# The six pairs of four neighbouring fields in three blocks instead of four with empty halves, and a new order of work

**Profiler page.** The page is one execution under the profiler, slowest core; times in us unless marked ns, Lnnn a source line. Parts: engine busy times, 40 slices in busy tenths (PEclk is TensorE's granted clock), DMA queues, the critical chain, the costliest instruction groups (busy, mean ns, idle before and its releaser), DMA issues.

```text
span 224.8 us, 5447 instructions
## 1 busy us (share of the span) xinstructions
PE 201.5 (90%) x1504; PEld 131.9 (59%) x1504; DVE 175.4 (78%) x214; ACT 164.6 (73%) x1265; POOL 153.9 (68%) x223
## 2 busy tenths in 40 slices
PE   0007799999999999999999999999999999999996
PEld 0005455465676666666666667676785777765583
DVE  7000246759999999999999999999998999999210
ACT  0022100029999999999999999999999989999311
POOL 4777777777777777777777777777773886867000
DMA  3899999997321331111111111111100000000000
GB/s 66 170 198 197 206 177 210 201 206 178 71 61 40 82 71 31 29 28 29 23 35 26 29 25 32 23 31 26 29 7 4 0 6 0 0 1 3 3 0 0
DMA packets 40921, 14.36 MB, mean 64 GB/s; under 512 B 37819, under 2 KB 38331, under 8 KB 40892
## 3 DMA queue, kind: packets, MB, share of 16 engines
q1 hardware_dynamic: 33916, 9.51, 22.8%
q0 software_dynamic: 4096, 4.20, 9.6%
q10 hardware_dynamic: 2880, 0.30, 1.2%
HBM read 14.00 MB, written 0.00 MB: 62 GB/s over the span
## 4 chain that ended last, share of the span: by engine, by line
PE 83%; POOL 8%; issue 3%; DMA 3%; DVE 1%; ACT 0%; DVEq 0%
PE slots L575 27%; PE slots L636 27%; PE z_ps L664 13%; POOL gathered L369 8%; PE slots L596 5%; PE slots L688 3%; PE slots L703 3%; PE slots L694 3%; DMA gathered<-in_tbl,ids_sb 2%; DMA ids_sb<-in_ids 1%; PE slots L711 1%; DVE rows L507 1%; DVE products L484 1%; PE slots L677 1%; PE z_ps L654 0%
## 5 line engine op out<-in xcount | busy, mean ns | idle before, releaser
L369 POOL DMA_INDIRECT gathered<-in_tbl,ids_sb x128 | 121.1, 946 | 40.1 <-issue 36.3
L423 ACT ACTIVATE rows<-rows 128x64 f32<-128x64 f32 x608 | 145.5, 246 | 2.7 <-DVE rows L507 2.6
L423 ACT ACTIVATION_READ_ACCUMULATOR rows<-rows 128x1 f32 x608 | 116.8, 192 | 0.0
L507 DVE TENSOR_TENSOR rows<-slots,gathered 128x1024 f32<-128x1024 f32 x60 | 70.8, 1213 | 4.3 <-PE slots L636 4.1
L636 PE MATMUL slots<-weights,e_pairs 64*128 64x256 f32 x512 | 65.9, 388 | 0.5 <-DVE rows L507 0.2
L575 PE MATMUL slots<-e_pairs,weights 64*128 64x256 f32 x448 | 64.7, 412 | 0.6 <-ACT e_pairs L415 0.6
L484 DVE TENSOR_TENSOR products<-slots,e_pairs 128x1024 f32<-128x1024 f32 x47 | 56.5, 1214 | 9.4 <-PE slots L575 9.4
L636 PEld LDWEIGHTS slots<-weights,e_pairs 64*128 64x128 f32 x512 | 48.0, 186 | 14.2 <-issue 10.4
L575 PEld LDWEIGHTS slots<-e_pairs,weights 64*128 64x128 f32 x448 | 42.4, 196 | 20.1 <-issue 16.4
L490 DVE TENSOR_TENSOR products<-slots,e_pairs 128x512 f32<-128x512 f32 x34 | 21.8, 681 | 20.3 <-PE slots L575 20.2
L384 POOL TENSOR_TENSOR rows<-rows 128x256 f32<-128x256 f32 (+4 forms) x75 | 29.7, 396 | 11.1 <-DVE rows L507 6.4
(11 more groups left out here) (39 smaller groups left out, 71.2 us busy)
## 6 DMA issues: line engine op xcount, KB each, us to landing
weights<-in_L_rec_w SPq DMA_DIRECT2D x48, 128.0 KB
gathered<-in_tbl,ids_sb POOLq DMA_INDIRECT x128, 2.5
weights<-in_L_rec_w SPq DMA_DIRECT2D x10, 64.0 KB
weights<-in_L_rec_w SPq DMA_DIRECT2D x6, 96.0 KB
w_sb<-in_W_top SPq DMA_DIRECT2D x1, 512.0 KB
w_sb<-in_W_top SPq DMA_DIRECT2D x32, 2.0 KB
w_sb<-in_W_top SPq DMA_DIRECT2D x24, 4.0 KB
weights<-in_L_rec_w SPq DMA_DIRECT2D x10, 32.0 KB, 2.1
```

What stands on the lines that cost most here:

```text
L369: pool.indirect_dma_start(out=gathered[:, t, x % GATHER_RING, f, :], out_offset=None, in_=tables[2 * m + f], in_offset=bass.IndirectOffset ...
L423: last = nc.scalar.activation(of, of, ACT.Copy, accum_out=row_sums_of(u)[:, t, k:k + 1])
L507: nc.vector.tensor_tensor(to, both_slots(s).rearrange("p o (t k) -> p o t k", t=TILES), fields.unsqueeze(1).broadcast_to((P, 2, TILES, 4 * ...
```

**Timings so far.**

| what | value |
|---|---|
| time, median of 3 runs | 226.64 us (226.25 to 226.88) |
| time of the profiled execution | 226.67 us |
| span in its profile | 224.8 us |
| TensorE busy (matmul) | 201.5 us, 90% |
| VectorE busy | 175.4 us, 78% |
| ScalarE busy | 164.6 us, 73% |
| GpSimd busy | 153.9 us, 68% |
| granted TensorE clock, mean | 1.0 |

**Reference program.**

```python
e = jnp.stack([tbl_0[ids[:, 0]], ..., tbl_31[ids[:, 31]]], axis=1)   # 512 x 32 x 64
pw = jnp.einsum('bpi,pij->bpj', e[:, ids_x, :], w)                  # w: 496 x 64 x 64
z = jnp.einsum('bpj,bpj->bp', pw, e[:, ids_y, :])                   # 512 x 496
h = jnp.concatenate([z, dense_ctx], axis=1)
h = jnp.maximum(h @ W_top1 + b_top1, 0.0)
h = jnp.maximum(h @ W_top2 + b_top2, 0.0)
y = h @ W_top3
```

**Modification.** In a left item with fields a, b, c, d, three output blocks take the place of four: the first slot's first half has (a,d) and (a,b) as two matmuls with 64 output channels, its second half (b,c) and (b,d) as one of 128; the second slot has (a,c) and (c,d) as two matmuls with 64, in its first half only. The product of the second slot and its sum into z_ps then cover 256 columns instead of 512. Two clearings of single_weights go, ScalarE still loads sixteen single matrices, now (a,b) and (a,d), after one clearing instead of three; SyncE loads eight more, (c,d), the dense inputs take other empty places of z, and the table ORDER is a new one. The old table has 37 reductions on VectorE, 76 on ScalarE and 15 on GpSimd; the new one has 39, 75 and 14. It has 18 sum steps where there were 20.

```diff
@@ -32,20 +32,20 @@
-F0.0 F0.1 I0.0 C0 F0.2 F0.3 I0.1 I0.2 F0.4 I0.3 I0.4 S4 I0.5 F0.5 I0.6 I0.7 I0.8 S8 F0.6 I0.9 S4 S4 F0.7 D0.0 D0.1 a0
-I0.10 I0.11 a1 v2 D0.2 D0.3 F0.8 S4 a3 I0.12 a5 I0.13 v4 F0.9 D0.4 D0.5 v9 a6 S4 I0.14 a7 D0.6 a8 F0.10 I0.15 I0.16
...
-a104 D1.22 p105 v101 D1.23 D1.24 a107 a108 p109 D1.25 L0.0 v106 I1.26 I1.27 p112 a111 D1.26 v110 a113 p114 L0.1 p115
-D1.27 D1.28 D1.29 p119 a116 v117 D1.30 a118 a120 a121 D1.31 a125 S8 a126 v122 I1.28 p124 I1.29 v123 p127 I1.30 M0
-I1.31 S8 R1 S4 J1.0 J1.1 Z1 J1.2 K1.0 J1.3 K1.1 K1.2 K1.3 L1.0 L1.1 M1
+F0.0 C0 F0.1 F0.2 I0.0 I0.1 F0.3 I0.2 I0.3 F0.4 I0.4 I0.5 F0.5 I0.6 S8 I0.7 I0.8 F0.6 I0.9 S8 S4 F0.7 D0.0 D0.1 I0.10
+D0.2 a1 a3 v0 I0.11 a4 D0.3 F0.8 v2 I0.12 S4 I0.13 a5 F0.9 D0.4 I0.14 a6 a7 a8 D0.5 I0.15 I0.16 F0.10 a9 D0.6 a11 S8
...
+p96 D1.22 p102 p105 p106 a107 a108 D1.23 S8 I1.26 D1.24 D1.25 v113 a109 p112 D1.26 a110 D1.27 I1.27 L0.0 a111 v115
+D1.28 D1.29 I1.28 a117 a118 a121 p114 v116 D1.30 S8 I1.29 D1.31 v119 p123 p125 p126 a122 v120 v124 I1.30 L0.1 I1.31
+a127 M0 S4 R1 S4 J1.0 J1.1 Z1 K1.0 K1.1 J1.2 J1.3 K1.2 K1.3 L1.0 L1.1 M1
@@ -126,10 +126,11 @@
     for s in ITEMS:
         if s[0] == "left":
             m, (q, r) = s[1], at[s]
-            for odd in range(2):
-                runs.append([pair(2 * m - 2 + odd, 2 * m), 2, 0, 32 * (q + odd) + r, 1 - odd])
-                runs.append([pair(2 * m - 2 + 2 * odd, 2 * m - 1 + 2 * odd), 1, 0, 32 * (q + odd) + r + 1 - odd, odd])
-                empty.append((q + odd, r + odd))
+            a, b, c, d = range(2 * m - 2, 2 * m + 2)
+            runs.append([pair(b, c), 2, 0, 32 * q + r, 1])
+            runs += [[pair(i, j), 1, 0, 32 * (q + z) + r + e, 0]
+                     for i, j, z, e in ((a, d, 0, 0), (a, b, 0, 1), (a, c, 1, 0), (c, d, 1, 1))]
+            empty += [(q + 1, r), (q + 1, r + 1)]
     for i, (g, first) in columns_of_rows().items():
         row, left = pair(i, 4 * g), FIELDS - 4 * g
         while left:
@@ -236,7 +237,8 @@
 
     def loads_of(r):
 
-        return sum(max(RANGES[r], 2 * (i // 2 + 1)) < RANGES[r + 1] for i in range(FIELDS - 2))
+        mixed = sum(max(RANGES[r], 2 * (i // 2 + 1)) < RANGES[r + 1] for i in range(FIELDS - 2))
+        return mixed + (RANGES[r + 1] - RANGES[r]) // 4
 
     def range_of(m):
         return max(r for r in range(len(RANGES) - 1) if RANGES[r] <= 2 * m)
@@ -336,9 +338,12 @@
         def _(sp):
             sp.dma_start(ids_sb[:], ids.rearrange("(t p) f -> p t f", p=P)).then_inc(ids_loaded, 16)
             for r in range(len(RANGES) - 1):
-                for i in range(FIELDS - 2):
+                for i in range(FIELDS):
                     j = max(RANGES[r], 2 * (i // 2 + 1))
                     k = RANGES[r + 1] - j
+                    if i % 4 == 2 and RANGES[r] <= i < RANGES[r + 1]:
+                        sp.dma_start(single_weights[0:64, i // 4, 1, :], w[pair(i, i + 1), :, :]
+                                     ).then_inc(weights_loaded[r], 16)
                     if k > 0:
                         sp.dma_start(weights[64 * (i % 2):64 * (i % 2) + 64, place(i, j):place(i, j) + k, :],
                                      w[pair(i, j):pair(i, j) + k, :, :].rearrange("p k l -> k p l")
@@ -392,11 +397,10 @@
         @block.scalar
         def _(act):
             act.dma_start(dense_raw[:], dense_ctx.rearrange("(t p) d -> p t d", p=P)).then_inc(dense_loaded, 16)
-            act.wait_ge(singles_cleared, 3)
+            act.wait_ge(singles_cleared, 1)
             for m in range(MS):
-                i = 2 * m
-                to = single_raw if m % 2 else single_weights
-                act.dma_start(to[0:64, m // 2, 1, :], w[pair(i, i + 1), :, :]).then_inc(singles_loaded, 16)
+                i, to = 4 * (m // 2), single_raw[0:64, m // 2, 1, :] if m % 2 else single_weights[0:64, m // 2, 0, :]
+                act.dma_start(to, w[pair(i, i + 3 if m % 2 else i + 1), :, :]).then_inc(singles_loaded, 16)
             act.dma_start(b1_sb[:], b_top1.rearrange("(t p) -> p t", p=P),
                           allow_slow_non_contiguous=True).then_inc(small_loaded, 16)
             act.dma_start(b2_sb[:], b_top2.rearrange("(t p) -> p t", p=P),
@@ -457,8 +461,6 @@
             nc.vector.memset(selector[:], 0.0).then_inc(constants_ready, 1)
             nc.vector.memset(zeros[:], 0.0).then_inc(constants_ready, 1)
             nc.vector.memset(identity[:], 0.0).then_inc(constants_ready, 1)
-            nc.vector.memset(single_weights[0:64, :, 0, :], 0.0).then_inc(singles_cleared, 1)
-            nc.vector.memset(single_weights[64:128, :, 1, :], 0.0).then_inc(singles_cleared, 1)
             nc.vector.memset(single_raw[0:64, :, 0, :], 0.0).then_inc(singles_cleared, 1)
             dve.wait_ge(constants_ready, 3)
             nc.vector.memset(selector[0:64, 31:32], 1.0).then_inc(constants_ready, 1)
@@ -487,10 +489,13 @@
                     else:
                         for odd in range(2):
                             wait_filled(dve, s, odd)
+
+                            c = 1 if what == "left" and odd else 2
                             nc.vector.tensor_tensor(
-                                to[:, 2 * odd:2 * odd + 2, :], slot(s, odd).rearrange("p (c b) -> p c b", c=2),
+                                to[:, 2 * odd:2 * odd + c, :],
+                                slot(s, odd).rearrange("p (c b) -> p c b", c=2)[:, 0:c, :],
                                 of[:, m - 1:m + 1, :] if what == "left" and not odd else
-                                of[:, m:m + 1, :].broadcast_to((P, 2, HALF)), ALU.mult).then_inc(products_ready, 1)
+                                of[:, m:m + 1, :].broadcast_to((P, c, HALF)), ALU.mult).then_inc(products_ready, 1)
                 elif s[0] == "duo":
                     h, g = s[1], DUOS[s[2]][0]
 
@@ -574,6 +579,11 @@
 
                 return nc.tensor.matmul(slot(s, odd)[:, HALF * c:HALF * c + HALF],
                                         weights_of.rearrange("k p l -> k (p l)"), fields, start=True, stop=True)
+
+            def tile(s, odd, j, weights_of, fields):
+
+                return nc.tensor.matmul(slot(s, odd)[64 * j:64 * j + 64, 0:HALF], weights_of, fields,
+                                        start=True, stop=True)
 
             def pair_weights(i, j):
                 half = 64 * (i % 2)
@@ -615,15 +625,16 @@
                     pe.wait_ge(weights_loaded[range_of(m)], 16 * loads_of(range_of(m)))
                     pe.wait_ge(singles_turned, 1)
                     pe.wait_ge(fields_ready, x + 1)
-                    of = e_pairs[:, m - 1, HALF * h:HALF * h + HALF]
+                    first, second = (e_pairs[:, k, HALF * h:HALF * h + HALF] for k in (m - 1, m))
+                    a, b, c = 2 * m - 2, 2 * m - 1, 2 * m
                     for odd in range(2):
                         free_slot(slot_at[s, odd])
-                    for odd in range(2):
-                        block(s, odd, 1 - odd, pair_weights(2 * m - 2 + odd, 2 * m), of[64 * odd:64 * odd + 64, :])
-                    second = e_pairs[64:128, m, HALF * h:HALF * h + HALF]
-                    for odd, single in enumerate((of[0:64, :], second)):
-                        block(s, odd, odd, single_weights[64 * odd:64 * odd + 64, g, :, :], single
-                              ).then_inc(slot_filled, 1)
+
+                    tile(s, 0, 1, single_weights[0:64, g, 0, :], first[0:64, :])
+                    tile(s, 0, 0, single_weights[64:128, g, 0, :], second[64:128, :])
+                    block(s, 0, 1, pair_weights(b, c), first[64:128, :]).then_inc(slot_filled, 1)
+                    tile(s, 1, 0, weights[0:64, place(a, c), :], first[0:64, :])
+                    tile(s, 1, 1, single_weights[0:64, g, 1, :], second[0:64, :]).then_inc(slot_filled, 1)
                 elif s[0] == "duo":
                     h, (g, a) = s[1], DUOS[s[2]]
                     pe.wait_ge(weights_loaded[range_of(2 * g)], 16 * loads_of(range_of(2 * g)))
@@ -649,8 +660,8 @@
                                          start=True, stop=False, skip_group_check=True)
                     pe.wait_ge(dense_ready, 1 + DENSE)
                     for t in range(TILES):
-                        for q in range(4):
-                            at = HALF * (q % 2) + P * t
+                        for q in (1, 3):
+                            at = HALF + P * t
                             nc.tensor.matmul(z_ps[32 * q:32 * q + 32, at:at + P],
                                              dense_sb[:, TILES * h + t, q, :], identity[:],
                                              start=False, stop=False, skip_group_check=True)
@@ -661,8 +672,9 @@
                         (_, h, n), odd = of_entry(e)
                         q, r = item_at[ITEMS[n]]
                         q += odd
-                        last = nc.tensor.matmul(z_ps[32 * q:32 * q + 32, :], selector[:, 31 - r:63 - r],
```

(24 more changed lines are left out.)

**Effect.** The edit cost 4.2% of the run time.

The changed kernel takes 235.91 us (median of six runs, 235.69 to 236.61) against 226.68 us (226.19 to 226.88) before: a ratio of 1.0418, 95% interval 1.0399 to 1.0436, or 9.2 us slower. The span of its profiled execution is 233.8 us; that of before was 224.8 us.

The account below looks back on a forecast made before the run. The prediction took TensorE to bound the kernel, closely followed by VectorE and ScalarE. Its terms, 226.64 - 1.5 (slack) - 0.7 (start) + 0.7 (fifth matmul), gave about 225.1 us, range 222.4 to 228.0.

Parts of the forecast that it names:

- TensorE bounds the kernel, closely followed by VectorE and ScalarE: Between 60 and 150 us: TensorE busy 89.72 of 90 us, ScalarE 89.48, VectorE 88.75; about 3 us real slack in TensorE.
- The blocks are nearly neutral, two rounds stay two rounds: TensorE in left items: two rounds of two half-row blocks stay two if 64-channel matmuls overlap in rows and columns.
- The strongest way to slower: Left items on TensorE: three rounds of 0.46 us instead of two, 7.4 us more, about 3 regained: 230.5 us; slower 0.22.
- 5.4 us leave VectorE, mostly off the path: Second-slot product of sixteen left items halves from 0.681 us: 16 x 0.34, about 5.4 us less VectorE work, mostly off the path.
- Half of about 3 us of slack comes back, -1.5 us: In the middle, perhaps half the 3 us TensorE slack, held up by VectorE and ScalarE, comes back: -1.5 us.
- The halved sums save little: TensorE's sums of left items: halving them saves little, as the other column groups still take 512 columns.
- A quarter of the fifth matmul shows, +0.7 us: Two more TensorE instructions in each of sixteen left items; a quarter of that shows: +0.7 us.
- The start gives 0.7 us: At the start, I0.3 goes ahead of the wait for F0.4's fields and clearing before loads is shorter: -0.7 us.

**Why the prediction was wrong.**

The main cause of the 9.2 us: each left item mixes two tile sizes, two 64x64 matmuls, one of 64x128, then two of 64x64 again (rows x columns of TensorE's array), and TensorE did not overlap one size with the other. An item took 1.79 us in three separate stretches (0.58, 0.62, 0.58). With all its six matmuls at 64x64, and nothing else of the change undone but that (c,d) and (b,d) change places, the item took 1.01 us and the kernel 226.82 us, 9.1 us less than the 235.91 us of the change and level with the kernel before (ratio 1.0027, 0.9994 to 1.0059). The Trainium skill (TensorEngine Tiling (Array Packing), Key Properties) says: "Changing tiling mode (not just tile) drains the TensorE". The traces agree, and put 0.20 us on such a change even between whole items (1.06 against 0.86 us for the same eight instructions of 64x128).

Point by point:

- **TensorE bounds the kernel, closely followed by VectorE and ScalarE.** Right. When TensorE's items grew, the other two lost 5.9 and 7.3 us of busy time between 60 and 150 us and the kernel paid most of it.
- **The blocks are nearly neutral, two rounds stay two rounds, if 64-channel matmuls overlap in rows and columns as the present blocks do.** This is the step that failed. The condition asked the wrong thing. 64x64 matmuls do overlap with each other, those on the same 64 rows too: in the changed kernel two of them on the same rows started at 101.35 and 101.36 us. What did not overlap was the 64x128 one ahead of them, although it was on the other 64 rows and wrote another slot. The prediction took the term as 0; by the traces it was 1.79 us, and 0.20 us for the slower start of what comes behind, less 0.86 to 1.06 us of an item before: 0.9 to 1.1 us per item. That is about 11 to 14 us for the twelve items after 60 us, by this estimate, of which 9.2 us were left, since TensorE was also held up less by the others.
- **The strongest way to slower: two matmuls on the same rows don't overlap, 16 x 0.46 us, 230.5 us.** The number of rounds, three, was right, and the mechanism was not. A round alone took 0.58 to 0.62 us and not 0.46, as each follows a change of size, and what comes behind starts 0.20 us slower. So even this case, given as 230.5 us (its own terms, 226.64 + 7.4 - 3, make 231.0), fell about 5 us short.
- **5.4 us leave VectorE, mostly off the path.** A product of 128x256 took 0.416 us against 0.681 for 128x512, so 16 x 0.265 = 4.2 us left with the short products. But the prediction left out that with the new table twelve more halves of items are multiplied one by one (46 products of a single slot instead of 34), and with two more reductions VectorE's busy time fell by only 1.5 us in all, from 175.44 to 173.98.
- **Half of about 3 us of slack comes back, -1.5 us.** About right in size, and hidden under the loss. Between 60 and 150 us of the chain of waits, the gaps of TensorE and what its groups of 64x128 took beyond 0.86 or 1.06 us add up to about 2.1 us before and 0.7 us after, by an estimate from these times. No run isolates this gain.
- **The halved sums save little.** Right: a sum of eight products takes 1.85 us in the chain before and after; where it has short instructions these are hidden behind the full ones (13 of the sixteen stand in one such stretch).
- **A quarter of the fifth matmul shows, +0.7 us.** The count of matmuls was not the price: five took 1.79 us and six took 1.01.
- **The start gives 0.7 us.** TensorE did begin earlier, at 15.7 instead of 17.9 us, but then had no work at the gather of a later field: 3.57 us busy between 32 and 37 us, where it was full before. No run isolates this term, and the loss is not in the start: against a kernel with the same new table but the left items as before, the changed kernel was 0.46 us behind at the transposes near 62 us and 7.00 us behind at those near 189 us, nine left items later. The new table alone on the old items left the time where it was (227.14 us, ratio 1.0009, 0.9993 to 1.0025), and the changed items in the old table took 237.52 us.

The trace of before held the warning. Eight instructions of 64x128 took 0.86 us behind their own kind and 1.06 us behind sums or transposes. The prediction used one stretch of 24 instructions behind a sum, 2.79 us = 1.06 + 0.86 + 0.86 within 0.01, and averaged it to 0.116 us each, which hid the price of a change of size. With it in view, a change that sets three pieces of different size one after another inside one item would have asked for its own term.

**What to carry to other kernels.**

Keep matmuls that are to run side by side in one tile size, as far as this kernel's fp32 matmuls of 64x64 and 64x128 show: here, cutting the one large matmul in two, more instructions for the same work, took an item from 1.79 to 1.01 us. When a change brings in a new matmul shape, read from the trace what the first group behind another shape costs against the second, and count the changes of shape, not the columns multiplied. An engine whose busy share stays at its limit can still be doing less: compare how many instructions it starts in a stretch.

**What the runs showed of the hardware.**

- A change between 64x128, 128x32 and transposing matmuls cost 0.20 us of TensorE (1.06 against 0.86 us for the eight instructions of 64x128 behind it); one 64x128 matmul between two pairs of 64x64 took 0.62 us by itself, where in a run of its own size four take 0.86 us.
- Six 64x64 matmuls on four quarters of the array took 1.01 us; four of them, one on each quarter, started at 106.31 and 106.33 us. The Trainium skill (TensorE: Matmul & The Clock Gate, Part 3: Packing small matmuls, The mechanism) says that small tiles of the array at different rows and columns overlap; the traces agree where all have the same size, and do not where 64x64 and 64x128 meet (three stretches, 0.58, 0.62 and 0.58 us).
- VectorE's 128x256 product took 0.416 us where the 128x512 one took 0.685: half the columns saved 39% of its time.
- Two 64x64 matmuls on different 64 rows of the array, which wrote different partitions of one slot of PSUM, started 0.01 us apart (106.79 and 106.80 us).
